# Folded keys, folded values and attention output in fp32 instead of fp16 pairs, in a windowed attention kernel

### What is the reference?

```python
xd = xw.reshape(b, nh, nw, DP, DR, DP, DR, c).max(axis=(4, 6))
q = (xq @ Wq + bq).reshape(b, nh * nw, NQ, NHEAD, HD).transpose(3, 0, 1, 2, 4)
k = (xd @ Wk + bk).reshape(b, nh * nw, NK, NHEAD, HD).transpose(3, 0, 1, 2, 4)
v = (xd @ Wv + bv).reshape(b, nh * nw, NK, NHEAD, HD).transpose(3, 0, 1, 2, 4)
attn = jnp.einsum('hbwpc,hbwqc->hbwpq', q * scale, k) + bias[:, None, None]
attn = jnp.where(mask, -jnp.inf, attn)
probs = jax.nn.softmax(attn, axis=-1)
out = jnp.einsum('hbwpq,hbwqc->hbwpc', probs, v)
out = out.transpose(1, 2, 3, 0, 4).reshape(b, nh * nw, NQ, NHEAD * HD) @ Wo + bo
```

### What does the change do?

The key and value projection keeps its fp16 parts. What it gives is copied once by ScalarE as fp32 (`kv32`). Both folds take one fp32 matmul where they took three fp16 ones, with fp32 weights. The folded values are copied once as fp32, four heads by ScalarE and two by VectorE; the tile and its transfers have as many bytes as the two fp16 parts had. The transposed probabilities are copied once by ScalarE as fp32, and `attend` takes one fp32 matmul where it took three fp16 ones. VectorE loses its three subtractions. Each fp32 matmul of the program shows as two matmul and two weight-load instructions in the trace. The diff, without the list of semaphores:

```diff
         kh_a, kl_a, k_b = (pair(n, [128, NK, WB], F16) for n in ("kh_a", "kl_a", "k_b"))
-        kv16 = pair("kv16_", [128, 2, KV], F16)
+        kv32 = pair("kv32_", [128, KV])
         folded_k = pair("folded_k", [128, HEADS, 2, KEYS])
-        folded_v = pair("folded_v", [128, HEADS, 2, C], F16)
-        vw = pair("vw", [HK, WB, 2, C], F16, count=3)
+        folded_v = pair("folded_v", [128, HEADS, C])
+        vw = pair("vw", [HK, WB, C], count=3)
         scores = pair("scores", [128, WH, HEADS, NK])
         top = sb("top", [128, WH * HEADS], BF16)
         total, inverse = (sb(n, [128, WH * HEADS]) for n in ("total", "inverse"))
-        ph, pl = (pair(n, [HK, TOK], F16) for n in ("ph", "pl"))
+        probs = pair("probs", [HK, TOK])
         wkv32, wkv16 = sb("wkv32", [128, 2, KV]), sb("wkv16", [128, 4, KV], F16)
-        wq32, wq16 = sb("wq32", [128, 2, PX]), sb("wq16", [128, 4, PX], F16)
-        wo32, wo16 = sb("wo32", [128, 2, C]), sb("wo16", [128, 4, C], F16)
+        wq32, wo32 = sb("wq32", [128, 2, PX]), sb("wo32", [128, 2, C])
         value_bias = sb("value_bias", [128, 2])
         key_bias32 = sb("key_bias32", [1, KV])
         key_bias16 = sb("key_bias16", [128, KV], F16)
...
             def spread_values(n):
                 k = n % 3
-                sp.wait_ge(v_fv, 2 * n + 2)
+                sp.wait_ge(a_fv, n + 1)
+                sp.wait_ge(v_fv, n + 1)
                 if n >= 3:
                     sp.wait_ge(p_av, n - 2)
                 for slot, h in enumerate(KEY_SLOTS):
...
             def constants():
                 dve.wait_ge(s_weight, 16 * 3)
-                for w32, w16 in ((wo32, wo16), (wkv32, wkv16), (wq32, wq16)):
+                for w32 in (wo32, wkv32, wq32):
                     done(nc.vector.tensor_scalar(w32[:], w32[:], UP, None, ALU.mult))
-                    done(nc.vector.tensor_copy(w16[:, 0:4:2, :], w32[:]))
-                    done(nc.vector.tensor_tensor(w16[:, 1:4:2, :], w32[:], w16[:, 0:4:2, :], ALU.subtract))
+                done(nc.vector.tensor_copy(wkv16[:, 0:4:2, :], wkv32[:]))
+                done(nc.vector.tensor_tensor(wkv16[:, 1:4:2, :], wkv32[:], wkv16[:, 0:4:2, :], ALU.subtract))
                 dve.wait_ge(s_const, 16 * 5)
                 done(nc.vector.tensor_scalar(key_bias32[:], key_bias32[:], UP, None, ALU.mult))
                 dve.wait_ge(g_const, 1)
...
             of_scores = acc(P_S, WH * HK).rearrange("p (a n) -> p a n", n=NK)
-            def low_keys_values(n):
-                dve.wait_ge(a_kv, n + 1)
-                nc.vector.scalar_tensor_tensor(kv16[n % 2][:, 1], acc(P_K, KV), 1.0 / UP, kv16[n % 2][:, 0],
-                                               ALU.mult, ALU.subtract).then_inc(v_kv, 1)
-
-            def low_folded_values(n):
-                t = folded_v[n % 2]
-                for part, (heads, view) in enumerate(folded_value_views()):
-                    dve.wait_ge(a_fv, 2 * n + part + 1)
-                    nc.vector.tensor_tensor(t[:, heads, 1], view, t[:, heads, 0], ALU.subtract).then_inc(v_fv, 1)
+            def move_late_values(n):
+                dve.wait_ge(p_fv, n + 1)
+                if n >= 2:
+                    dve.wait_ge(s_vw[(n - 2) % 3], 16 * HEADS * ((n - 2) // 3 + 1))
+                heads, view = folded_value_views()[1]
+                nc.vector.tensor_copy(folded_v[n % 2][:, heads], view).then_inc(v_fv, 1)
             def pool_keys(n):
...
                     dve.wait_ge(g_probs, n)
                 nc.vector.reciprocal(inverse[:], total[:]).then_inc(v_inv, 1)
-            def low_probs(n):
-                dve.wait_ge(a_p, n + 1)
-                nc.vector.tensor_tensor(pl[n % 2][:], acc(P_T, TOK, slice(0, HK)), ph[n % 2][:],
-                                        ALU.subtract).then_inc(v_p, 1)
-
             def add_input(n):
                 k = n % SLOTS
                 dve.wait_ge(p_av, n + 1)
...
                     add_input(j - 3)
                 if inside(j):
                     maxima(j)
-                if inside(j - 2):
-                    low_probs(j - 2)
                 if inside(j + 4):
                     pool_keys(j + 4)
-                if inside(j + 2):
-                    low_keys_values(j + 2)
                 if inside(j):
                     totals(j)
                     invert_totals(j)
                 if inside(j + 1):
-                    low_folded_values(j + 1)
+                    move_late_values(j + 1)
         @block.scalar
         def _(act):
...
                 nc.scalar.activation(kh_a[k][:], pooled_a[k][:], ACT.Copy)
                 nc.scalar.activation(k_b[k][0:CB], pooled_b[k][0:CB], ACT.Copy).then_inc(a_keys, 1)
-            def high_keys_values(n):
+            def move_keys_values(n):
                 act.wait_ge(p_kv, n + 1)
                 if n >= 2:
                     act.wait_ge(p_fv, n - 1)
-                nc.scalar.activation(kv16[n % 2][:, 0], acc(P_K, KV), ACT.Copy, scale=1.0 / UP).then_inc(a_kv, 1)
+                nc.scalar.activation(kv32[n % 2][:], acc(P_K, KV), ACT.Copy, scale=1.0 / UP).then_inc(a_kv, 1)
             def move_folded_keys(n):
                 act.wait_ge(p_fk, n + 1)
...
                     last = nc.scalar.activation(to, given, ACT.Copy)
                 last.then_inc(a_fk, 1)
-            def high_folded_values(n):
+            def move_early_values(n):
                 act.wait_ge(p_fv, n + 1)
                 if n >= 2:
                     act.wait_ge(s_vw[(n - 2) % 3], 16 * HEADS * ((n - 2) // 3 + 1))
-                for heads, view in folded_value_views():
-                    nc.scalar.activation(folded_v[n % 2][:, heads, 0], view, ACT.Copy).then_inc(a_fv, 1)
+                heads, view = folded_value_views()[0]
+                nc.scalar.activation(folded_v[n % 2][:, heads], view, ACT.Copy).then_inc(a_fv, 1)
             def exps(n):
                 act.wait_ge(p_sub, n + 1)
...
                 nc.scalar.activation(scores[n % 2][:].rearrange("p g h n -> p (g h n)"), acc(P_S, WH * HK), ACT.Exp,
                                      scale=SCALE / UP).then_inc(a_exp, 1)
-            def high_probs(n):
+            def move_probs(n):
                 act.wait_ge(p_t, n + 1)
                 if n >= 2:
                     act.wait_ge(p_av, n - 1)
-                nc.scalar.activation(ph[n % 2][:], acc(P_T, TOK, slice(0, HK)), ACT.Copy).then_inc(a_p, 1)
+                nc.scalar.activation(probs[n % 2][:], acc(P_T, TOK, slice(0, HK)), ACT.Copy).then_inc(a_p, 1)
             for j in range(-3, STEPS + 2):
                 if inside(j - 2):
-                    high_probs(j - 2)
+                    move_probs(j - 2)
                 if inside(j + 3):
                     high_keys(j + 3)
                 if inside(j + 1):
...
                 if inside(j):
                     exps(j)
                 if inside(j + 2):
-                    high_keys_values(j + 2)
+                    move_keys_values(j + 2)
                 if inside(j + 1):
-                    high_folded_values(j + 1)
+                    move_early_values(j + 1)
         @block.tensor
         def _(pe):
...
                 k = n % 2
                 pe.wait_ge(g_low, 2 * n + 2)
                 if n:
-                    pe.wait_ge(v_kv, n)
+                    pe.wait_ge(a_kv, n)
                 if n >= 5:
                     pe.wait_ge(v_y, n - 4)
                 operand = [(0, kh_a[k]), (1, kh_a[k]), (0, kl_a[k]), (2, k_b[k]), (3, k_b[k])]
...
                         last = mm(o, key_bias16[:, cols], ones_rows[:], stop=True)
                 last.then_inc(p_kv, 1)
-            terms = ((0, 0), (0, 1), (1, 0))
-
             def fold_keys(n):
-                kv = kv16[n % 2]
-                pe.wait_ge(v_kv, n + 1)
+                kv = kv32[n % 2]
+                pe.wait_ge(a_kv, n + 1)
                 if n:
-                    pe.wait_ge(v_fv, 2 * n)
+                    pe.wait_ge(a_fv, n)
+                    pe.wait_ge(v_fv, n)
                 for turn in TURNS:
                     for part in range(2):
-                        for step, (sw, sk) in enumerate(terms):
-                            for h in turn:
-                                rows = head_rows(h, 0)
-                                slot, at = (0, 0) if h < 4 else (2, 256)
-                                last = mm(acc(key_columns(h) + 128 * part, KEYS),
-                                          wq16[rows, slot + sw, 128 * part:128 * part + 128],
-                                          kv[rows, sk, at:at + KEYS], start=step == 0, stop=step == 2)
+                        for h in turn:
+                            rows = head_rows(h, 0)
+                            chunk, at = (0, 0) if h < 4 else (1, 256)
+                            last = mm(acc(key_columns(h) + 128 * part, KEYS),
+                                      wq32[rows, chunk, 128 * part:128 * part + 128],
```

(35 more changed lines are left out.)

### Where does the old version spend its time?

The page is one execution under the profiler, slowest core; times in us unless marked ns, Lnnn a source line. Parts: engine busy times, 40 slices in busy tenths (PEclk is TensorE's granted clock), DMA queues, the critical chain, the costliest instruction groups (busy, mean ns, idle before and its releaser), DMA issues.

```text
span 636.6 us, 24502 instructions; the slowest of 8 cores (626.3 to 636.6 us)
## 1 busy us (share of the span) xinstructions
PE 413.9 (65%) x10156; PEld 345.4 (54%) x10156; DVE 491.3 (77%) x861; ACT 285.8 (45%) x578; POOL 327.9 (52%) x618
## 2 busy tenths in 40 slices
PE   0000000000458998988888999889999988979984
PEld 0000000000246887777776887777787777867864
DVE  2789978778736977878886888796897877968763
ACT  0000000000037675666655766665776656756641
POOL 6000000000287777668575677785876866868510
PEclk9999999999969998999998999998999999999986
DMA  8999999999106899779687799986887887878654
GB/s 263 338 344 345 332 335 347 343 345 334 51 1 151 193 220 221 179 200 212 181 212 183 191 214 221 197 226 180 199 230 206 210 212 200 214 203 193 161 139 137
DMA packets 81874, 141.02 MB, mean 222 GB/s; under 512 B 9570, under 2 KB 58980, under 8 KB 75620
## 3 DMA queue, kind: packets, MB, share of 16 engines
q1 hardware_dynamic: 80640, 138.45, 78.7%
q10 hardware_dynamic: 1124, 1.01, 0.7%
HBM read 76.50 MB, written 25.17 MB: 160 GB/s over the span
## 4 chain that ended last, share of the span: by engine, by line
PE 62%; DMA 18%; DVE 9%; issue 7%; POOL 1%; ACT 1%; SPq 1%; DVEq 0%; POOLq 0%; ACTq 0%
PE ps L592 58%; DMA stat_x<-stat_source 18%; DVE stats L417 5%; PE ps L695 5%; DVE part L421 1%; SPq L231 1%; ACT folded_k L550 0%; DVE x_buf L492 0%; DVE folded_v L450 0%; POOL z_b L300 0%; DVE pl L486 0%; POOL pooled_b L300 0%; POOL z_a L300 0%; ACT kv L543 0%; POOL pooled_a L300 0%
## 5 line engine op out<-in xcount | busy, mean ns | idle before, releaser
L550 ACT ACTIVATE folded_k<-ps 128x1024 f32<-128x1024 f32 (+1 forms) x128 | 96.8, 808 | 119.4 <-PE ps L592 119.4
L417 DVE BATCH_NORM_STATS2 stats<-stat_x 128x6 f32<-128x512 f32 x192 | 117.4, 676 | 34.0 <-DMA stat_x<-stat_source 33.4
L536 ACT ACTIVATE kh_a<-pooled_a 128x128 f16<-128x128 f32 x64 | 19.8, 310 | 190.6 <-POOL pooled_b L300 188.8
L592 PE MATMUL ps<-ph,vw 96*128 96x64 f16 (+1 forms) x2048 | 93.1, 199 | 2.7 <-DVE pl L486 1.7
L592 PEld LDWEIGHTS ps<-ph,vw 96*128 96x128 f16 (+1 forms) x2048 | 77.8, 107 | 26.4 <-issue 24.2
L450 DVE TENSOR_TENSOR folded_v<-ps,folded_v 128x768 f16<-128x768 f32 (+1 forms) x128 | 87.2, 723 | 5.7 <-ACT folded_v L558 5.7
L443 DVE SCALAR_TENSOR_TENSOR kv<-ps,kv 128x384 f16<-128x384 f32 x64 | 35.7, 558 | 68.9 <-ACT kv L543 68.9
L592 PE MATMUL ps<-pl,vw 96*128 96x64 f16 (+1 forms) x1024 | 86.9, 197 | 2.9 <-issue 2.9
L558 ACT ACTIVATE folded_v<-ps 128x768 f16<-128x768 f32 (+1 forms) x128 | 76.3, 648 | 14.3 <-PE ps L592 9.2
L344 POOL TENSOR_TENSOR rstd<-spread,power 128x2 f32<-128x2 f32 x1 | 0.7, 720 | 155.8 <-DVE spread L433 155.8
L592 PE MATMUL ps<-part,same_group 128*128 128x1 f32 x2 | 0.6, 362 | 122.0 <-DVE part L421 122.0
(11 more groups left out here) (103 smaller groups left out, 1070.7 us busy)
## 6 DMA issues: line engine op xcount, KB each, us to landing
stat_x<-stat_source SPq DMA_DIRECT2D x48, 1024.0 KB, 22.0
vw<-folded_v SPq DMA_DIRECT2D x384, 96.0 KB, 3.8
x_buf<-x SPq DMA_DIRECT2D x64, 384.0 KB, 6.2
y<-x_buf SPq DMA_DIRECT2D x64, 384.0 KB, 4.3
wkv<-Wkv ACTq DMA_DIRECT2D x1, 384.0 KB, 12.8
wq<-Wqt ACTq DMA_DIRECT2D x1, 256.0 KB, 16.7
wo<-Wo ACTq DMA_DIRECT2D x1, 192.0 KB, 7.3
out_bias<-out_bias_hl ACTq DMA_DIRECT2D x8, 0.4 KB, 6.3
```

Of the source, the lines that this page charges most:

```text
L417: last = nc.vector.bn_stats(stats[:, i * (CHUNK // BN) + b, :], stat_x[k][:, BN * b:BN * b + BN])
L536: nc.scalar.activation(kh_a[k][:], pooled_a[k][:], ACT.Copy)
L550: last = nc.scalar.activation(to, given, ACT.Copy)
L592: return nc.tensor.matmul(o, left, right, start=start, stop=stop, skip_group_check=True)
```

### What were the times without the change?

| what | before |
|---|---|
| time, median of 3 (range) | 643.65 us (641.73 to 645.86) |
| the profiled execution, its time | 638.51 us |
| its span on the slowest core | 636.6 us |
| TensorE matmul busy | 413.9 us, 65%, 10156 instructions |
| TensorE weight load busy | 345.4 us, 54%, 10156 instructions |
| VectorE busy | 491.3 us, 77% |
| ScalarE busy | 285.8 us, 45% |
| GpSimd busy | 327.9 us, 52% |
| chain that ended last | TensorE 62%, DMA 18%, VectorE 9%, issue 7% |
| span by core | 626.3 to 636.6 us |
| mean granted TensorE clock by core | 0.959 to 0.977 |
| program bytes over the instruction queue (q8) | 81 packets, 1.33 MB |

### Faster or slower?

The edit cost 10.0% of the run time.

| | before | after |
|---|---|---|
| median (range) | 642.69 us (638.78 to 645.86, 4 runs) | 703.4 us (702.22 to 703.56, 3 runs) |
| profiled execution, time / span | 638.51 / 636.6 us | 702.22 / 700.3 us |

The ratio is 1.1004, 95% interval 1.0946 to 1.1061: the change makes the kernel 10% slower. A fourth run of the changed kernel, 807.94 us, is left out: the cores of one die showed a granted clock of 0.81 to 0.83 in it against 0.97 to 0.99 on the other.

What follows compares the result with a forecast made beforehand. TensorE was taken as the bound: fp32 matmuls add 0.4 us a step, fewer code stalls return 0.12, so 64 x 0.28 = 18 us slower, less some 3 us while the pipeline fills: about 659 us, range 634 to 690.

Steps and rivals of the forecast that it cites:

- TensorE bounds the kernel: Over the 64 steps, TensorE was said to be the bound, its chain of waits taking 62% of the span.
- VectorE's relief lies off its path: VectorE, busy 77% of the span, was said to lose work only off TensorE's deciding path.
- the first part of the attention output: In each step, this stage was to go from 0.74 to about 0.90 us with fp32 instructions.
- The risk sentence: If 128-column fp32 weight loads are not hidden behind matmuls, up to 50 ns more each and a time above 680 us.
- The folds: Per step, key fold from 0.84 to about 0.87 us and value fold from 0.61 to about 0.73 us.
- The gaps: TensorE's issue stalls, 0.57 us a step, looked like code waits; a fifth less of them gives back 0.12 us.
- The strongest way to the other side: Removing VectorE's three subtractions returns up to 0.5 us a step, code stalls less too, about 630 us; faster had chance 0.2.

### Why was the prediction wrong?

It forecast 659 us (634 to 690) and the kernel took 703.4 us. The direction and the engine were right; one term, priced by the wrong part of the instruction, was mis-sized sevenfold, and a second, of the other sign, as much.

**TensorE bounds the kernel, and VectorE's relief lies off its path: right for the most part.** VectorE lost 118 us of work. Taking its three subtractions out of the kernel before, with TensorE's instructions left as they were, brought 13.6 us (628.24 for 641.83).

**The term that failed: the first part of the attention output (128 of the 192 channels), forecast to go from 0.74 to 0.90 us a step, took 1.84.** The sum priced fp32 instructions by what they stream, two cycles for each token column, 55 ns for 64 tokens. It took that rate from the attention scores, whose fp32 weights are 64 columns for 96 tokens, where the stream is the longer of the two, so that the weight load could not be seen. The attention output has it the other way: 128 weight columns for 64 tokens. **The main cause of the loss is the fp32 load of 128 weight columns, 111 ns for each of two instructions a matmul, against 30 ns from instruction to instruction for the fp16 parts.** Streaming 32, 64 or 128 tokens past those weights left 111 to 112 ns, 96 weight columns made it 85, and writing the stage as two column tiles of 64 weight columns brought the stage to 1.09 us and the kernel to 649.5 us. With both folds in fp32 and the whole attention output in fp16 parts the kernel took 637.05 us. In figures: 1.13 of the 1.75 us that TensorE's step got longer, 72 us in 64 steps, more than the net loss.

The Trainium skill, page "TensorE: Matmul & The Clock Gate", section "LDWEIGHTS (loading the stationary operand)", puts a weight load at its columns divided by 1.2 ns, whatever its rows. By it 128 columns are 107 ns and 96 are 80 (estimates from that page); the runs show 111.6 and 85, and the same 0.83 ns for each further column, so for fp32 loads it agrees to within 5 ns. For fp16 loads of 64 weight columns it does not: in the second part of the attention output of the kernel before, a pair of column tiles came every 32 ns, where 64 columns by that rule are 53 (estimate from that page). The section "Weight-path perf modes — Fast Weight Load (FWL) and DoubleRow" says that the faster load is on with 128 weights whose type is not FP32. The fp16 stage, 128 weight columns every 29 to 30 ns, agrees with that, and so does the fp32 stage at 111 ns.

**The risk sentence had the right place and the wrong mechanism.** It said that loads of 128 columns might not hide behind matmuls, for a time above 680 us. They do hide: doubling the stream cost 0.05 us in the stage of 1.84. They are longer than what they hide behind. The price it named, 50 ns more an instruction, was near the 56 measured (111 for 55). No row that the prediction read showed an fp32 load of 128 columns, so nothing there made this the less likely case.

**The folds: small terms, too small.** Forecast 0.03 (keys) and 0.12 us (values) a step more, measured 0.32 and 0.25. The key fold's starting point was read too high as well: 0.84 us is the group's own duration with its tail, and from its start to the next stage it is 0.78. Both have fp32 loads of 128 columns too, but on four row tiles side by side. In the key fold the instructions start 6 to 7 ns apart within a group of four and 91 to 92 ns to the next, 112 ns for four: the four loads run side by side. The first group of a stage is longer by about 100 ns. With the folds alone in fp32 the kernel took 637.05 us, no slower than before.

**The gaps: right in kind, mis-sized by a factor of seven.** The forecast gave back 0.12 us a step for a fifth less instructions; 0.8 us came back, since no gap is left, and with the gaps went the stretches at the low clock (some 0.1 of the 0.8). The step of 6.45 us that the prediction took as almost without a gap held a pause of 0.44 in the key fold; without any it is 6.01. In these kernels the gaps did not shrink in proportion to the count of instructions; they went as TensorE took longer for 256 instructions. The profile page shows program code coming in packets of 16 KB, 81 before and 64 after, and (20312 - 15960) / (81 - 64) = 256 matmul and load instructions for each packet; the kernel with the folds alone in fp32 fits too, with 18008 instructions and 72 packets. Of the gaps of before, 249 of 265 stand at one place in such a block of 256. The four kernels set it out. The second column is the step without gaps times 256 over TensorE's instructions a step (324, 288, 288, 256), the third the pauses over 0.35 us between 200 and 600 us, summed and divided by eight cores:

| kernel | us for 256 instructions | gaps for a core |
|---|---|---|
| before | 4.7 | 36.7 us |
| folds alone in fp32 | 5.8 | 9.4 us |
| all fp32, first part in two column tiles | 6.2 | 1.3 us |
| after | 7.8 | 0 us |

That the packet's arrival is what TensorE waits for at those places is argued from the spacing and the packets. No run changed the code transfers themselves, and so it is not shown beyond that.

**The strongest way to the other side, about 630 us by VectorE's relief:** that relief is real and worth 14 us, in a kernel whose TensorE work is unchanged. Here it had next to nothing to give back: TensorE was busy 49.7 of each 50 us.

### What carries over to other kernels?

When fp16 parts become one fp32 matmul, price each of its two instructions at the longer of the streamed columns and the weight columns, 0.83 ns each at full clock in these runs and some 5 ns more (58.5, 85 and 111.6 ns for 64, 96 and 128 weight columns). With 128 weight columns and 64 tokens the weights decide, and two column tiles of 64 weight columns (58.5 ns a pair) do the work of one full-width instruction (111.6 ns). Take the rate of a form from rows in which the term you need is the longer one. And read stalls by instruction number as well as by time: here gaps that came at a fixed count of instructions went as the engine got slower, and so part of the slowdown was free: with 0.57 us a step more work in the folds the kernel took no longer.

### What did the runs show of the hardware that was not expected?

**With less to stream the clock was lower.** With half the tokens in the first part of the attention output, the granted clock was 0.916 to 0.941 by core, and 0.973 to 0.988 with all of them and 0.991 to 0.999 with twice as many. Stretches of 5 us of the half-token kernel, columns as above:

```profile
425.00:430.00 5.00, 5.00 (x99) 4.58 (x99) 2.48 (x4) 1.58 (x4) 2.16 (x5) 1.00 0.77 237
430.00:435.00 5.00, 4.95 (x65) 4.28 (x63) 1.69 (x4) 3.13 (x8) 4.46 (x9) 0.92 0.60 178
435.00:440.00 5.00, 5.00 (x62) 4.55 (x59) 2.05 (x4) 0.85 (x1) 1.21 (x3) 0.50 0.62 156
440.00:445.00 5.00, 5.00 (x60) 4.33 (x59) 1.31 (x3) 3.22 (x8) 3.51 (x7) 0.90 0.50 161
445.00:450.00 5.00, 4.95 (x99) 4.45 (x97) 2.82 (x5) 2.26 (x4) 1.68 (x4) 1.00 0.47 107
```

The profile has TensorE busy in nearly all of each stretch, and yet the clock is at 1.2 GHz (0.50) from 435 to 440 us, behind the half-token stage that began at 431.69 us. Why it fell was not tried further. The time followed: 736.87 us for a kernel whose step at full clock is 7.74 us. The changed kernel itself ends so: on three of its eight cores the clock was at 1.2 GHz from some 27 us before the end on, on the others only over the last 6 to 7 us, but for one stretch of 3.4 us more on one of them. Those three took 21 us from the last maximum to the end, the others 15.5 to 15.8. On the profiled core, one of the three, stretches of 10 us:

```profile
660.00:670.00 10.00, 9.67 (x154) 8.22 (x154) 3.34 (x6) 4.51 (x8) 0.84 (x1) 1.00 0.57 132
670.00:680.00 10.00, 8.63 (x85) 7.49 (x86) 2.78 (x5) 2.73 (x6) 0.84 (x1) 0.65 0.49 115
680.00:690.00 10.00, 9.87 (x66) 9.10 (x66) 1.81 (x3) 1.19 (x2) 0.84 (x1) 0.50 0.35 92
```

TensorE was busy 8.63 of 10 us where the clock fell. It is about 6 us of the 63.7 by which the two profiled spans differ: the slowest core's time from its last maximum to its end was 21.3 us for 15.1 before. The kernel before had the low clock at its end too, over the last 8 to 24 us by core.

**Fp32 loads overlap matmuls on the same rows.** With 128 tokens the stream is about 107 ns at the rate of the scores and the load as much, and both fit in 111.6 ns although every instruction of the stage has the same 96 rows.
